# Routing in parts: turns, ranks and logits ahead of the projections, the pair choice in halves

**Profile.** The page is one execution under the profiler, slowest core; times in us unless marked ns, Lnnn a source line. Parts: engine busy times, 40 slices in busy tenths (PEclk is TensorE's granted clock), DMA queues, the critical chain, the costliest instruction groups (busy, mean ns, idle before and its releaser), DMA issues. The chain is left out here.

```text
span 1246.3 us, 23497 instructions
## 1 busy us (share of the span) xinstructions
PE 981.9 (79%) x6629; PEld 828.4 (66%) x6630; DVE 837.1 (67%) x2723; ACT 579.7 (47%) x1206; POOL 544.2 (44%) x693
## 2 busy tenths in 40 slices
PE   9958837856677676777687640499999999999997
PEld 7848835644556465556565440388888888888886
DVE  7824435746768898988977865266666666666665
ACT  3434513574775857475654221244444444444443
POOL 3310001022133475766757655355555554555454
PEclk9979969976878877787878655699999999999999
DMA  9668576900010010000001010111111111111110
GB/s 356 272 186 283 173 204 153 280 21 20 20 52 19 22 51 15 30 15 23 24 14 35 28 36 34 41 51 35 45 48 50 41 48 52 48 41 47 49 40 2
DMA packets 83329, 93.55 MB, mean 75 GB/s; under 512 B 7708, under 2 KB 75548, under 8 KB 79929
## 3 DMA queue, kind: packets, MB, share of 16 engines
q1 hardware_dynamic: 74201, 75.33, 20.6%
q0 software_dynamic: 9056, 17.33, 4.2%
HBM read 56.07 MB, written 38.32 MB: 76 GB/s over the span
## 5 line engine op out<-in xcount | busy, mean ns | idle before, releaser
L1837 POOL DMA_INDIRECT out_dram<-res,index x155 | 155.2, 1001 | 216.9 <-DVE res L1903 190.9
L1946 ACT ACTIVATE sil<-ps_h 128x512 f32<-128x512 f32 x155 | 92.5, 597 | 253.5 <-PE ps_h L1998 253.5
L1868 DVE TENSOR_TENSOR act_rows<-ps_h,sil 128x512 f32<-128x512 f32 x155 | 107.2, 692 | 133.8 <-ACT sil L1946 133.8
L2017 PE MATMUL ps_y<-r_raw,aT 128*128 x1240 | 163.7, 275 | 0.0
L159 POOL DMA_INDIRECT slots<-x_sb,r_pos x128 | 129.7, 1013 | 57.7 <-issue 37.4
L2017 PEld LDWEIGHTS ps_y<-r_raw,aT 128*128 128x128 f32 x1240 | 150.7, 192 | 0.1
L1996 PE MATMUL ps_h<-r_raw,uTh 128*128 x310 | 136.7, 441 | 1.6 <-DVE uTl L1862 1.6
L1997 PE MATMUL ps_h<-r_raw,uTh 128*128 x310 | 123.9, 400 | 0.0
L1998 PE MATMUL ps_h<-r_raw,uTl 128*128 x310 | 122.4, 395 | 0.0
L1093 PE MATMUL ps_q<-wqkv,zT 128*128 128x256 f32 x256 | 112.3, 530 | 0.0
L1093 PE MATMUL ps_q<-zT,wqkv 128*128 128x128 f32 x256 | 70.5, 367 | 36.4 <-DVE ps_q L1061 21.6
(11 more groups left out here) (261 smaller groups left out, 2346.5 us busy)
## 6 DMA issues: line engine op xcount, KB each, us to landing
wc<-in_mixing_weights SPq DMA_DIRECT2D x8, 2048.0 KB, 14.9
slots<-zero SPq DMA_DIRECT2D x4, 2652.0 KB, 23.2
pay<-slots SPq DMA_DIRECT2D x39, 272.0 KB, 2.8
x_sb<-in_token_rows SPq DMA_DIRECT2D x8, 1088.0 KB, 6.3
sblk<-coefficients SPq DMA_DIRECT2D x16, 256.0 KB, 6.1
mixed<-mo SPq DMA_DIRECT2D x16, 256.0 KB, 8.0
gin<-mixed SPq DMA_DIRECT2D x16, 256.0 KB, 15.1
r_raw<-in_L_ffn_W SPq DMA_DIRECT2D x8, 508.0 KB
```

Source lines behind the costliest of these rows:

```text
L1837: nc.gpsimd.indirect_dma_start(out_rows, bass.IndirectOffsetOnAxis(at, 0), res[:, m % RES, :], None, bounds_check=TOKENS - 1, oob_is_err=F ...
L1868: nc.vector.tensor_tensor(act_rows[:, k], ps_h[:, k, :, DFF:], sil[:, k], ALU.mult).then_inc(s_act, 1)
L1946: nc.scalar.activation(sil[:, k], ps_h[:, k, :, 0:DFF], ACT.Silu).then_inc(s_sil, 1)
L2017: ins = nc.tensor.matmul(dst, aT[:, k, (2 * e + h) * P:(2 * e + h + 1) * P], raw[:, 4 + h, col], start=(h == 0), stop=(h == 1))
```

**Timings so far.**

| what | value |
|---|---|
| time, median of 3 (lowest to highest) | 1237.05 us (1233.66 to 1241.64) |
| the profiled execution: its own time, its span | 1248.24 us, 1246.3 us |
| TensorE busy / VectorE busy / ScalarE busy / GpSimd busy | 981.9 / 837.1 / 579.7 / 544.2 us |
| granted TensorE clock, mean of the execution | 0.866 |
| projections of the rounds, first to last start | 258.8 to 678.7 us |
| sign of the projected state, ScalarE `L1372` x64 | 57.4 us busy, mean 896 ns |
| window 540 to 580 us: TensorE, VectorE, ScalarE busy | 29.30, 36.46, 26.04 of 40 us |
| window 340 to 380 us: the same | 28.27, 26.47, 31.29 of 40 us |

**Computes.**

```python
# x: 8 x 32 x 64 x 128 (float32)
x = x + spherical_conv(layer_norm(x))            # FFT, Legendre, complex channel mixing, back
t = x as tokens;  u = layer_norm(t)
x = t + u + one_hots(opcode(u))                  # nibbles, shift, 2 * one-hot in columns 32..51
z = layer_norm(x)                                # spiking attention; the 8 batch entries are time steps
q, k, v = lif(bn(z @ W.T + b))                   # lif: v += (x_t - v) / 2; spike = v >= 1; reset to 0
o = lif(((q @ k.T) * 0.125) @ v, 0.5)            # 8 heads
x = x + lif(bn(o @ W3.T + b3))
r = layer_norm(x)                                # mixture of 8 experts, the best 2 of each token
logits = r @ Wg + bg;  w = softmax(top2(logits))
x = x + sum over the two experts of w * ((silu(a) * g) @ W2 + b2)
```

**Change tried.** The choice of the pair is split in two functions, the best expert in slot 7 and the second with the pair in slot 0 of the next round. On TensorE turns, route turns, logits (a quarter at a time) and ranks are issued between the output projection and the projection of a slot, ranks in slot 1. On ScalarE part of the row work and the copies behind the turns are issued ahead of the sign of the projection. On VectorE prefix sums, opcode flags, value and places move one slot on, and on GpSimd the gap, the payload and the scatters.

```diff
+
+            val = top[:, n]
+            chain.link(nc.vector.tensor_reduce(val, lg[:, :, :], AXX, ALU.max))
+            chain.link(nc.vector.tensor_tensor(low[:, :, :], lg[:, :, :], wide(val), ALU.is_lt))
+            chain.link(nc.vector.scalar_tensor_tensor(low[:, :, :], low[:, :, :], float(E), num[:, :, :], ALU.mult, ALU.add))
+            chain.link(nc.vector.tensor_reduce(lead[:, n, :], low[:, :, :], AXX, ALU.min))
+
         def route_choose(dve, v, rows=None, limit=0):
+
+            route_leader(dve, v, rows, limit)
+            route_second(dve, v, rows, limit)
+
+        def route_leader(dve, v, rows=None, limit=0):
 
             chain = Chain(dve, s_rpick, v * CHOOSE_LINKS, rows, limit)
             dve.wait_ge(s_lg, v + 1)
             dve.wait_ge(s_rn, v + 1)
             need(dve, s_paid, v)
-            wide = lambda x: x.unsqueeze(2).broadcast_to([P, NT, E])
             by_tile = lambda x: x.rearrange("p (b j) e -> p b j e", j=2)
             chain.link(nc.vector.tensor_tensor(by_tile(lg[:, :, :]), by_tile(logits_bank(v).rearrange("p (q e) -> p q e", e=E)),
                                                payload(SCALE, v).unsqueeze(3).broadcast_to([P, B, 2, E]), ALU.mult))
             chain.link(nc.vector.tensor_tensor(lg[:, :, :], lg[:, :, :], bg[:, :].unsqueeze(1).broadcast_to([P, NT, E]), ALU.add))
-
-            def largest(n):
-
-                val = top[:, n]
-                chain.link(nc.vector.tensor_reduce(val, lg[:, :, :], AXX, ALU.max))
-                chain.link(nc.vector.tensor_tensor(low[:, :, :], lg[:, :, :], wide(val), ALU.is_lt))
-                chain.link(nc.vector.scalar_tensor_tensor(low[:, :, :], low[:, :, :], float(E), num[:, :, :], ALU.mult, ALU.add))
-                chain.link(nc.vector.tensor_reduce(lead[:, n, :], low[:, :, :], AXX, ALU.min))
-
-            largest(0)
+            largest(chain, 0)
             chain.link(nc.vector.tensor_tensor(first_pick[:, :, :], num[:, :, :], wide(lead[:, 0, :]), ALU.is_equal))
             chain.link(nc.vector.scalar_tensor_tensor(lg[:, :, :], first_pick[:, :, :], -3e38, lg[:, :, :], ALU.mult, ALU.add))
-            largest(1)
+            assert chain.n == LEADER_LINKS, chain.n
+
+        def route_second(dve, v, rows=None, limit=0):
+
+            chain = Chain(dve, s_rpick, v * CHOOSE_LINKS + LEADER_LINKS, rows, limit)
+            largest(chain, 1)
             nc.vector.tensor_tensor(pair[:, 1, :], lead[:, 0, :], lead[:, 1, :], ALU.max)
...
@@ -984,7 +994,7 @@
             chain.link(nc.vector.scalar_tensor_tensor(pair[:, 2, :], pair[:, 2, :], -1.0, pair[:, 1, :], ALU.add, ALU.add))
             nc.vector.tensor_tensor(chosen[:, 0:NT, :], pair_no[:, :].unsqueeze(1).broadcast_to([P, NT, PAIRS]),
                                     pair[:, 2, :].unsqueeze(2).broadcast_to([P, NT, PAIRS]), ALU.is_equal).then_inc(s_ch, 1)
-            assert chain.n == CHOOSE_LINKS, chain.n
+            assert chain.n + LEADER_LINKS == CHOOSE_LINKS, chain.n
 
         def route_start(dve, v, rows=None, limit=0):
 
@@ -1155,14 +1165,14 @@
             pe.wait_ge(s_z, w * G + g + 1)
             need(pe, s_zT, w * G + g)
             if g == 0:
-                need(pe, s_rz, (w - 3) * G + 3)
+                need(pe, s_rz, (w - 2) * G)
             for q in range(G):
                 ins = nc.tensor.transpose(ps_t[:, 0, q * P:(q + 1) * P], z[:, g * G + q, :], ident[:, :])
             ins.then_inc(s_tr, 1)
 
         def route_bank(v, g):
 
-            return ps_q[:, g % 2] if v >= NP2 - 2 else ps_t[:, g % 2]
+            return ps_q[:, g % 2] if v >= NP2 - 2 else ps_t[:, 0]
 
         def logits_bank(v):
 
@@ -1180,6 +1190,8 @@
             elif g == 0:
                 pe.wait_ge(s_zT, min(v + 3, NP2) * G)
                 need(pe, s_rz, v * G - 1)
+            elif v < NP2 - 2:
+                pe.wait_ge(s_rz, v * G + g)
             elif g == 1:
                 need(pe, s_ranked, v)
             else:
@@ -1190,6 +1202,8 @@
 
         def route_logits(pe, v, g0=0, g1=G):
             pe.wait_ge(s_rz, v * G + g1)
+            if v < NP2 - 2 and g0 == 0:
+                need(pe, s_ranked, v)
             if v == 0:
                 pe.wait_ge(s_centred, 2)
             if v == NP2 - 1:
@@ -1355,7 +1369,8 @@
         def route_major(act, v, g):
 
             act.wait_ge(s_rt, v * G + g + 1)
-            need(act, s_lg, v)
+            if g == 0:
+                need(act, s_lg, v)
             nc.scalar.activation(rT[:, g * G:(g + 1) * G, :].rearrange("p q k -> p (q k)"), route_bank(v, g), ACT.Copy).then_inc(s_rz, 1)
...
@@ -1471,18 +1486,20 @@
                     if b == 6 and i < NP2:
                         masked(dve, i, 0)
                     if b == 0 and r >= 1:
-                        route_start(dve, r - 1, output_done[r], NT - 2)
+                        route_second(dve, r - 1, output_done[r], NT - 2)
+                    if b == 1 and r >= 1:
+                        route_start(dve, r - 1, output_done[r], NT - 1)
+                        route_turned_over(dve, r - 1)
                     if b == 1 and r >= 0:
                         route_stats(dve, r, output_done[r])
-                    if b == 1 and r >= 1:
-                        route_turned_over(dve, r - 1)
-                    if b == 2 and r >= 1:
+                    if b == 2 and n < NP2:
+                        ffn_flags(dve, n, later, 5)
+                    if b == 3 and n < NP2:
+                        ffn_value(dve, n, later, 5)
+                    if b == 3 and r >= 1:
                         route_place(dve, r - 1)
-                    if b == 2 and r >= 0:
+                    if b == 3 and r >= 0:
                         route_scale(dve, r)
-                    if b == 3 and n < NP2:
-                        ffn_flags(dve, n, later, 5)
-                        ffn_value(dve, n, later, 5)
                     if b == 4 and n < NP2:
                         ffn_shift(dve, n, later, 10)
                         ffn_add(dve, n, later, 10)
@@ -1490,8 +1507,10 @@
                         z_statistics(dve, n)
                     if b == 6 and m < NP2:
                         finish_statistics(dve, m, later, output_done[v] if v >= 0 else None, 4)
+                    if b == 6 and v >= 0:
+                        output_done[v].upto(9)
                     if b == 7 and r >= 0:
-                        route_choose(dve, r, output_done[v], 12)
+                        route_leader(dve, r, output_done[v], 12)
 
                 for i in range(NP2):
                     for b in range(B):
@@ -1514,6 +1533,7 @@
                         masked(dve, w, b // 2 + 1)
                     add_late(dve, FIRST_LATE + b)
 
+                route_second(dve, w - 2, early, 12)
                 slot(0)
                 route_stats(dve, w - 1, early)
                 slot(1)
@@ -1556,15 +1576,15 @@
                 def beside(i, b):
 
                     n, m, r = i + 1, i + 2, i - 2
-                    if b == 0 and r >= 1:
+                    if b == 1 and r >= 1:
                         gap_of(pool, r - 1)
-                    if b == 1 and r >= 1:
+                    if b == 2 and r >= 1:
                         pay(pool, r - 1)
                     if b == 2 and r >= 0:
                         route_deviation(pool, r)
-                    if b >= 3 and r >= 1:
-                        upto_q = (0, 3, 7, 11, 12, 13) if i < NP2 - 1 else (0, 3, 7, 11, 14, NT)
-                        scatter(pool, r - 1, upto_q[b - 3], upto_q[b - 2])
+                    if b >= 4 and r >= 1:
+                        upto_q = (0, 4, 6, 8, 10) if i < NP2 - 1 else (0, 4, 8, 12, NT)
+                        scatter(pool, r - 1, upto_q[b - 4], upto_q[b - 3])
 
                 for i in range(NP2):
                     for b in range(B):
@@ -1573,8 +1593,8 @@
                             deviation_2(pool, i + 1)
                         if b == 7 and i + 2 < NP2:
                             deviation(pool, i + 2)
-                        if b == 0 and i >= 4:
-                            scatter(pool, i - 4, 13, NT)
+                        if b < 3 and i >= 4:
+                            scatter(pool, i - 4, 10 + 2 * b, 12 + 2 * b)
                         if k >= 1:
                             add_output(pool, *divmod(k - 1, B))
                         beside(i, b)
...
@@ -1612,33 +1632,40 @@
                 for g in range(1, G):
                     z_rows(act, 0, g)
 
-                def behind(i, b):
+                def ahead(i, b):
 
                     n, r = i + 1, i - 2
-                    if b in (0, 1, 2) and i < NP2:
+                    if b in (0, 1, 2):
                         major(act, i, b + 1)
                     if b == 0 and n < NP2:
-                        u_rows(act, n, 0, 10)
-                    if b == 0 and r >= 1:
+                        u_rows(act, n, 0, 4)
+                    if b == 1 and n < NP2:
+                        u_rows(act, n, 10, 14)
```

(89 more changed lines are left out.)

**Forecast.** VectorE was taken to set the pace in steady rounds; 2.6 plus 0.6 plus up to 1.7 less 0.8 gave 2.4 to 4.1 us a round, 12 to 20 in five, rounds 1 and 2 returning 5: 1249 us, range 1226 to 1264.

**After the run.** New time over old: 1.0417, so slower.

The changed kernel takes 1289.22 us (median of three, 1285.30 to 1290.32) against 1237.05 us: ratio 1.0417, 95% interval 1.0376 to 1.0457. It is 52 us slower, outside the range that was given.

A forecast was written before the change was run, and what follows sets the result against it.

The forecast's parts named there:

- The wait at the rank product: Before slot 1's reset VectorE idles 6.6 us where it idled 4.0: 2.6 us more, less 0.8 in slot 1's end.
- The change takes these away: no block of logits: Steady rounds: VectorE's waits, about 7 us of 56 in the round read, go; ScalarE's rows fill its projection wait.
- Rounds 1 and 2 should return some 5 us: Rounds 1 and 2, which have no ranks, were to give back some 5 us.
- Slots 6, 7 and 0: Around slots 7 and 0, ScalarE's rows, turn and first projection exposed: 2 to 4 us waiting for 2.3, up to 1.7 more.
- The row statistics: On VectorE, five row statistics leave gaps where they cost about 0.07 us for 0.2: 0.6 us a round.

**Why the prediction was wrong.**

The forecast was 12 us slower, 1226 to 1264 us; the kernel became 52 us slower. The main cause: two pieces of routing were put ahead of a projection while what they wait for is VectorE work of the slot just before. The rank product (the matmuls that rank the tokens of each pair) in slot 1 waits for the pair choice, which now ends slot 0; the first quarter of the logits in slot 4 waits until the places, now in slot 3, have read the ranks out of the shared PSUM columns. Both feed the loop of projection, sign and reset that paces the rounds. With both put behind their projections, and nothing else altered, the kernel took 1249.63 us, 0.8% above the kernel before instead of 4.2%. Of the two, the forecast had the first and lacked the second.

- **The wait at the rank product: right in kind, near in size.** The prediction held that VectorE would idle 6.6 us ahead of slot 1's reset, where it had idled 4.0 us, and would lose a wait of 0.8 us behind it: 1.8 us more. The trace has 5.80 us, and over rounds 3 to 6 it is 1.5 us a round more. VectorE stood there although the ranks were done at 483.58 us, and the prefix sums that read them ran only at 487.95 us, behind the reset in VectorE's order. The Trainium skill, in "Perfetto Trace Analysis", section "Tensor Engine Instruction (MATMUL, LD_WEIGHTS)", calls VectorE's queue a strict FIFO; the trace agrees, by these 4.4 us in which ready work stood behind a wait. With the rank product alone behind the projection the kernel took 1268.19 us, 21 us less than the changed kernel: moving it saves more than the 1.5 us a round that it had added, as the kernel before had waited around this place, too.
- **"The change takes these away: no block of logits": the step that failed.** The prediction counted the logits, spread over four slots, as a gain, put their cost in slot 4 at nothing, and never asked what the first quarter waits for in its new place. The edit of the wait and the move of the places both stood in the diff. The quarter waited 3.16 us for the places, and VectorE 4.33 us for what followed: a term that the sum of 2.4 to 4.1 us a round did not have. With the places back in slot 2, and the opcode flags in slot 3 in exchange, the wait was gone and the kernel took 1273.04 us; with the quarter alone behind its projection it took 1275.03 us. Measured over rounds 3 to 6, a round has 4.3 us more of waiting in slot 4, 1.5 us around the ranks and slots 1 and 2, 1.3 us in slots 6, 7 and 0, 0.3 us of small gaps, and 0.7 us less of work on VectorE: about 6.8 us, by which the rounds grew (27.2 / 4). The missing term is the largest.
- **Why that wait must be there.** Logits and ranks share a bank, and in it the logits' 128 columns are among the ranks' 476, so the first logits would overwrite ranks that are still to be read. The Trainium skill, "PSUM — Partial Sum Buffer", section "PSUM bank collisions raise a hardware error", has PSUM guarded by bank and quadrant and not by address. So by that rule free columns of a bank that another engine reads at the time would need an order too. No run here tried other columns or another bank.
- **"Rounds 1 and 2 should return some 5 us": wrong.** Round 1 took 51.3 us for 50.4, round 2 54.5 for 49.4. Round 2 has no ranks to wait for, but in it VectorE has little to do in slot 3 and then waited 5.23 us for logits, turn, projection and sign in a row. With the quarter behind the projection that wait was 1.17 us and the round 51.0 us. So here TensorE's work ahead of a projection was hidden only as long as VectorE's side work of the slot before lasted.
- **Slots 6, 7 and 0: about right.** The shortened choice was to leave ScalarE's work, a turn and a projection uncovered there: 2 to 4 us of waiting, estimated, where 2.3 us had stood, so up to 1.7 us more. In the round that was read it is 4.26 us, 2.0 us more; over rounds 3 to 6 it is 1.3 us a round more.
- **The row statistics: mis-sized.** For the gaps that five statistics leave where they no longer fill the pauses between short steps, 0.6 us a round was estimated. VectorE's time that is neither busy nor a listed wait in rounds 3 to 6 went from 232.2 - 195.4 - 30.9 = 5.9 us to 259.4 - 192.7 - 59.8 = 6.9 us: about 0.25 us a round, whatever fills it.

The direction was right, the size short by a factor of more than four. Some 10 us of the loss, most of it in the first rounds and the last, remain without a tested cause. So do some 12 us in rounds 3 to 6, which the total hides: with both pieces moved back, VectorE still waited 25.7 us around slots 5, 7 and 0, where it had waited 13.7 us in the kernel before, and the change saved about as much around slots 1 and 2 (17.2 us of waiting before, 3.0 us then).

**What to carry to other kernels.**

Before work is moved ahead of an instruction on the pacing loop, list what each piece waits for in its new place, with the diff's other moves applied: a producer that moves one slot later and a consumer that moves one slot earlier can meet on the path although each move alone looks harmless. Here the two pieces whose input came from the pacing engine's work just before belonged behind the loop's instruction. When a fix brings the total back, compare the waits place by place: a gain at one place can hide a cost at another. That the moved work is no larger says nothing: busy times here changed by 2 us and the time by 52 us.

**What was not expected of the hardware.**

TensorE's lower clock came to lie on the loop. Stretches of TensorE in the kernel after (length, busy time of TensorE, its weight loads, VectorE, ScalarE and GpSimd, granted clock, DMA):

```profile
374.48:380.66 6.18, 6.18 (x31) 5.26 (x30) 1.81 (x10) 1.07 (x2) 0.00 (x0) 0.51 0.07 19
...
483.40:485.80 2.40, 2.40 (x23) 1.89 (x22) 0.00 (x0) 1.70 (x5) 0.00 (x0) 1.00 0.00 0
...
504.90:510.40 5.50, 5.46 (x23) 4.91 (x24) 2.43 (x10) 0.60 (x1) 0.36 (x1) 0.51 0.00 0
511.10:514.60 3.50, 3.41 (x29) 2.79 (x26) 2.84 (x9) 2.23 (x5) 2.01 (x3) 1.00 0.00 0
```

Behind the 3.16 us of waiting in slot 4 the granted clock was 0.51, about the lower level of 1.2 GHz; TensorE had also stood 4.56 us ahead of slot 3's attention. The quarter of the logits took 1.85 us there and 1.01 us in slot 5, at a clock of 1.00; the projection took 3.27 us (507.52 to 510.79) where the prediction had taken about 2 us from slot 1. So a wait of 3.16 us on TensorE became one of 4.33 us on VectorE, part of it by slower matmuls.

That the wait brought the clock down is not shown. In round 2 (the first row) the quarter had stood no such wait, only 1.35 us of idle time ahead of the attention before it, and ran at 0.51 too. The kernel before had such stretches as well, and its mean granted clock over rounds 3 to 6 was 0.79, that of the kernel after 0.76. One of them, in the kernel before:

```profile
505.00:508.20 3.20, 3.08 (x20) 2.67 (x21) 3.20 (x14) 0.95 (x2) 2.59 (x3) 0.50 0.22 69
```

VectorE was busy for all of these 3.20 us, so the slow matmuls held up nothing there. In the kernel after VectorE stood waiting for them.
